# Six norms of a two-layer perceiver kernel: rows scaled by a diagonal matrix on TensorE

## The chip, the cores and the metric

The kernel runs on one core of a Trainium2 chip. The time is device microseconds (us) of one execution of the whole program, the median of several runs.

## The reference

The input `x` has 64 rows of 256 values; a context `ctx` has 6272 rows of 64. Six blocks follow each other, each reads the normed `x` and adds its result to `x`:

```python
def _layernorm(x, axis=-1, eps=1e-05):
    m = jnp.mean(x, axis=axis, keepdims=True)
    v = jnp.var(x, axis=axis, keepdims=True)
    return (x - m) / jnp.sqrt(v + eps)

x = x + _L0_xattn_ref(_layernorm(x), ctx_512, ...)   # a: 16 heads on the first 64 context rows, causal
x = x + _L0_attn_ref(_layernorm(x), ...)             # b: a gated projection, which norms its input once more
x = x + _L0_ffn_ref(_layernorm(x), ...)              # c: 8 experts with low-rank additions
x = x + _L1_xattn_ref(_layernorm(x), ctx_512, ...)   # d: 16 heads over all 6272 context rows
x = x + _L1_attn_ref(_layernorm(x), ...)             # e: 32 heads, causal
x = x + _L1_ffn_ref(_layernorm(x), ...)              # f: 32 experts, 8 of them per row
```

Block b norms its already normed input again: with `xn = (x - m) * rsqrt(v + eps)` the inner norm works on `xn`, and `xn` itself is added to the result.

## The kernel before

The kernel is written by hand, engine by engine: each engine has its own list of instructions in a fixed order, and they wait for each other through named semaphores (`ev("...")`, `then_inc`, `wait_ge`). An engine that waits holds up all that stands behind on its own list. `x` stays in the tile `res` (64 partitions x 256 columns, float32) from beginning to end. Block d is the long one: after its queries are made it goes through the 49 context tiles of 128 rows, in three units, with scores, exponentials, weighted sums and running sums of the denominators (about 105 to 250 us of the span). Blocks a, b, c lie ahead of it, e and f behind.

Each block begins with a norm, and each norm is the same chain over four engines:

- VectorE (`norm`, L654, and `norm_b`, L663): `bn_stats` and `bn_aggr` over the rows of `res` give mean and variance per row. L658 adds epsilon to the variance: `var_eps`, one column of 64 partitions, event "variance".
- GpSimd (`norm_scale`, L422): L426 raises `var_eps` to the power -0.5, one column (two in norm b), event "rstd".
- VectorE: L660 writes `nrm = (res - mean) * rstd`, 64x256, event "norm". Norm b writes two such copies: L671 into `nrm2`, with the rstd of both norms in one, for TensorE, and L673 into `nrm`, with the first norm's rstd, which L807 adds to `res`.
- TensorE (`turn_x`, L1078): L1085 transposes the two halves of 128 columns into PSUM (event `t_xT_psum`), followed by a few warm-up matmuls on ones (`keep_warm`, L1075).
- VectorE copies the transposed rows to `xT` (`turned_twice`, L698; in block b L804 with gamma and beta), from which the block's first matmuls read.

In GpSimd's list the powers stand at these places: norm a first, once the constants `cst` are loaded; then one long multiply of the context by the rotary cosines (L437), which waits for the loads `ctx` and `rope` and for both "a_shifted" events of block a's softmax (VectorE, L757); behind it the powers of b, c and d; then the queries' rotation and the sums of the probabilities of block d; last the powers of e and f. 

In TensorE's list, ahead of `turn_x` of a stand the start's warm-up matmuls and block a's key and value projections (L1153, L1156), behind it `mask_scores` (L1093) and the query projection (L1165). Between block a and `turn_x` of b stand `fold_keys(0)` and `(1)` (L1142), which wait for the load `wr`; ahead of `turn_x` of c `fold_keys(3)` and nine warm-up matmuls. Around `turn_x` of d stand the folds of the output weights (L1279), the transposes of the keys (L1237) and the first queries (L1302). On VectorE, behind `norm` in its list, come at once the steps that need its result: for d the copy to `xT` and then the keys' low parts (`keys_low`, L878).

Loads are all issued by the sync engine in a written order (`load`, L363); `cst` is the second, `x` the first.

Of the kernel before, what the change touches and what calls it, by code (L numbers as in the profile page):

```python
# [20 lines left out]
ALU = mybir.AluOpType  # L21
# [3 lines left out]
P = 128  # L25
S = 64
D = 256
DC = D // P
EPS = 1e-5
FMAX = float(np.finfo(np.float32).max)  # L30
# [26 lines left out]

C_ID, C_ADDA, C_CAPA, C_ADDE, C_CAPE, C_PAR, C_BLKA, C_BLKE, C_ROPE, C_ONE, C_NH = (
    0, 128, 192, 256, 320, 384, 386, 394, 410, 666, 667)
C_N = 672  # L60


def constants():

    c = np.zeros((P, C_N), np.float32)
    p = np.arange(P)
    row = p % S
    col = np.arange(S)
# [96 lines left out]


NORMS = ("a", "b", "c", "d", "e", "f")


def variances(t):  # L170

    return NORMS.index(t) + 1 + (t != "a")

W = dict(start=11, xT=3, d_xT=3, a_softmax=8, a_probs=2, a_o=2, a_oT=2, b_norm=4, b_gate=4, c_norm=9,
         max=2, d_norm=2, max_row=1, e_norm=5, e_xT=2, e_softmax=14, e_probs=1, e_o=2, e_oT=2, f_norm=11)
# [7 lines left out]
def build(nc, dram, out):  # L185
    with ExitStack() as ctx:
# [82 lines left out]

        cst = at("cst", R10, [P, C_N])  # L270
        res = at("res", R10 + C_N, [S, D])
        nrm = at("nrm", R10 + C_N + D, [S, D])
        nrm2 = at("nrm2", R10 + C_N + 2 * D, [S, D])
        e_bp = at("e_bp", R10 + C_N + 2 * D, [S, D])
        xT = at("xT", R10 + C_N + 3 * D, [P, DC, 2, S])
        vec = at("vec", VEC, [P, 512])
# [11 lines left out]
        warm_data = at("warm_data", R6 + 3240, [P, P], BF16)  # L288

        ident = cst[:, C_ID:C_ID + P]  # L290
        rope_q = cst[0:X_HALF, C_ROPE:C_ROPE + 4 * S].rearrange("p (n s) -> p n s", n=4)


# [2 lines left out]
        def cols(w, rows=P):  # L296
            used[0] += w
            assert used[0] <= 512
            return vec[0:rows, used[0] - w:used[0]]

        stats, mean_var, var_eps, rstd = cols(6, S), cols(2, S), cols(2, S), cols(2, S)
        qT = cols(DC * S).rearrange("p (c s) -> p c s", c=DC)
        row_max, row_sum, row_inv = cols(16), cols(16), cols(16)
        columns = cols(2 * DC + 4 + 2 * DC + DC * C_E)
# [37 lines left out]
        def link(eng, ins):  # L342

            eng.wait_ge(ev("dve_step"), mark(ins))
# [76 lines left out]
        def _(pool):  # L421
            def norm_scale(t):  # L422

                n = 2 if t == "b" else 1
                pool.wait_ge(ev("variance"), variances(t))
                pool.tensor_tensor(rstd[:, 0:n], var_eps[:, 0:n], cst[0:S, C_NH:C_NH + 1].broadcast_to([S, n]),  # L426
                                   ALU.pow).then_inc(ev("rstd"), 1)

            pool.memset(kv[:, :, L:L + 2], 1.0).then_inc(ev("kv_ones"), 1)
            loaded(pool, "cst")  # L430
# [220 lines left out]

        @block.vector
        def _(dve):
            def norm(t, src, dst):  # L654

                link(dve, dve.bn_stats(stats, src))
                link(dve, dve.bn_aggr(mean_var, stats))
                dve.tensor_scalar(var_eps[:, 0:1], mean_var[:, 1:2], EPS, None, ALU.add).then_inc(ev("variance"), 1)  # L658
                dve.wait_ge(ev("rstd"), 1 + NORMS.index(t))
                dve.tensor_scalar(dst, src, mean_var[:, 0:1], rstd[:, 0:1], ALU.subtract,  # L660
                                  ALU.mult).then_inc(ev("norm"), 1)

            def norm_b():  # L663

                link(dve, dve.bn_stats(stats, res[:, :]))
                link(dve, dve.bn_aggr(mean_var, stats))
                dve.tensor_scalar(var_eps[:, 0:1], mean_var[:, 1:2], EPS, None, ALU.add).then_inc(ev("variance"), 1)
                dve.tensor_scalar(var_eps[:, 1:2], mean_var[:, 1:2], 1.0 + EPS, EPS * EPS, ALU.mult,
                                  ALU.add).then_inc(ev("variance"), 1)
                dve.wait_ge(ev("rstd"), 1 + NORMS.index("b"))  # L670
                dve.tensor_scalar(nrm2[:, :], res[:, :], mean_var[:, 0:1], rstd[:, 1:2], ALU.subtract,  # L671
                                  ALU.mult).then_inc(ev("norm_b2"), 1)
                dve.tensor_scalar(nrm[:, :], res[:, :], mean_var[:, 0:1], rstd[:, 0:1], ALU.subtract,  # L673
                                  ALU.mult).then_inc(ev("norm"), 1)

            lh = L // 2
            sin = rope_sb[:, 0, :, :]
# [105 lines left out]


            loaded(dve, "x")
            norm("a", res[:, :], nrm[:, :])
            loaded(dve, "cst")
            for c in range(DC):
                key_blocks("a", c)
            value_blocks("a")  # L790
# [12 lines left out]
            for c in range(DC):  # L803
                dve.tensor_scalar(xT[:, c, 0, :], bank(0, S, c * S), gamma[:, c:c + 1], beta[:, c:c + 1],  # L804
                                  ALU.mult, ALU.add).then_inc(ev("b_xT"), 1)
            dve.wait_ge(ev("norm"), 1 + NORMS.index("b"))
            link(dve, dve.tensor_tensor(res[:, :], res[:, :], nrm[:, :], ALU.add))  # L807
            dve.wait_ge(ev("dt_exp"), 2)
            link(dve, dve.reciprocal(dt_inv, dt_sum))
            link(dve, dve.tensor_scalar(dt_w, dt_e, dt_inv, None, ALU.mult))  # L810
# [17 lines left out]
            ins = dve.tensor_tensor(res[:, :], bank(0, D, rows=slice(0, S)), res[:, :], ALU.add)  # L828
# [1 line left out]
            dve.wait_ge(ev("b_done"), 1)  # L830


            norm("c", res[:, :], nrm[:, :])
            turned_twice("c")
            rope_sin(1, 0)
            dve.wait_ge(ev("c_inh"), 1)
# [74 lines left out]
                                  ALU.subtract).then_inc(ev("q_low"), 1)  # L911


            norm("d", res[:, :], nrm[:, :])
            turned_twice("d", 5)
            for n in range(KEYS_FIRST, KEYS_FIRST + 4):
                keys_low(n)
# [103 lines left out]
            add_halves("d_added", UNITS * QT, SUM_BANK, False)  # L1021


            norm("e", res[:, :], nrm[:, :])
            loaded(dve, "ebias")
            link(dve, dve.tensor_tensor(res[:, :], res[:, :], e_bp[:, :], ALU.add))
            turned_twice("e")
# [6 lines left out]
            link(dve, dve.tensor_tensor(res[:, :], bank(2, D, rows=slice(0, S)), res[:, :], ALU.add))  # L1034


            norm("f", res[:, :], nrm[:, :])
            turned_twice("f")

            dve.wait_ge(ev("f_logits"), 1)  # L1040
# [12 lines left out]
            for u in range(F_STEPS):  # L1053
                b = u % 2
# [15 lines left out]
        def _(pe):  # L1070
# [4 lines left out]
                    pe.matmul(bank(b), warm_data[:, :], warm_data[:, :].unsqueeze(1).broadcast_to([P, BANK // P, P]),  # L1075
                              start=True, stop=True)

            def turn_x(t, src, norm, b=0, warm=(0, 7)):  # L1078

                if norm == "b":  # L1080
                    pe.wait_ge(ev("norm_b2"), 1)
                else:
                    pe.wait_ge(ev("norm"), 1 + NORMS.index(norm))
                for c in range(DC):
                    ins = pe.transpose(bank(b, S, c * S), src[:, c * P:(c + 1) * P], ident[0:S, 0:S])  # L1085
                ins.then_inc(ev(t + "_xT_psum"), 1)
                keep_warm(*warm)

# [63 lines left out]
            for c in range(DC):  # L1152
                ins = pe.matmul(bank(1, S, c * S), a_wkv[:, c * P:(c + 1) * P], a_ctx[:, 0, :],  # L1153
                                start=True, stop=True)
            ins.then_inc(ev("a_k_psum"), 1)
            pe.matmul(bank(2, D), a_ctx[:, :, :].rearrange("p e s -> p (e s)"), a_wkv[:, D:2 * D],  # L1156
                      start=True, stop=True).then_inc(ev("a_v_psum"), 1)
            loaded(pe, "cst")
            turn_x("a", nrm, "a")
            mask_scores("a")  # L1160
            loaded(pe, "awq")
            pe.wait_ge(ev("a_xT"), 1)
            for c in range(DC):
                for d in range(DC):
                    ins = pe.matmul(bank(3, S, c * S), a_wq[:, d, c * P:(c + 1) * P], xT[:, d, 0, :],  # L1165
                                    start=(d == 0), stop=(d == DC - 1))
# [5 lines left out]
            keep_warm(W["b_norm"], 0)  # L1172


            turn_x("b", nrm2, "b", warm=(W["xT"], 1))
            loaded(pe, "bw")
            pe.wait_ge(ev("b_xT"), DC)
            for e in range(2 * B_INNER // P):
                for d in range(DC):
                    ins = pe.matmul(bank(1, S, e * S), b_win[:, d, e * P:(e + 1) * P], xT[:, d, 0, :],  # L1180
                                    start=(d == 0), stop=(d == DC - 1))
# [12 lines left out]
            pe.wait_ge(ev("qk_fold"), 1)  # L1194
            fold_keys(3)
            keep_warm(W["c_norm"], 1)
            turn_x("c", nrm, "c", warm=(W["xT"], 1))
            pe.wait_ge(ev("c_xT"), 1)
            for d in range(DC):
                ins = pe.matmul(bank(1, C_E), xT[:, d, :, :].rearrange("p e s -> p (e s)"), c_wr[:, d, :],  # L1200
# [89 lines left out]
            keep_warm(W["d_norm"], 6)  # L1290


            turn_x("d", nrm, "d", 5, warm=(W["d_xT"], 7))
            fold_output(FOLDS_EARLY - 1)
            loaded(pe, "wq")
            pe.wait_ge(ev("d_xT"), 1)
# [197 lines left out]

            mask_scores("e")
            keep_warm(W["e_norm"], 0)
            turn_x("e", nrm, "e", warm=(W["e_xT"], 6))
            loaded(pe, "ew")
            pe.wait_ge(ev("e_xT"), 1)
            for name, b, col in (("k", 1, D), ("q", 3, 0)):  # L1500
# [10 lines left out]


            keep_warm(W["f_norm"], 5)
            turn_x("f", nrm, "f", warm=(W["xT"], 5))
            loaded(pe, "fwr")
            pe.wait_ge(ev("f_xT"), 1)
            for d in range(DC):
# [111 lines left out]
```

## Time and profile before

| | us |
|---|---|
| median of 3 runs | 301.0 |
| the runs | 300.8, 301.0, 305.06 |
| the profiled execution | 300.96 |
| its span, from first to last instruction | 299.2 |

All durations and moments below are of the profiled execution and count from the start of its span. Engines are named as the profile names them: PE is TensorE's matmuls, PEld its weight loads, DVE is VectorE, ACT ScalarE, POOL GpSimd. A row of a timeline has its start in us, its length in us, engine, line, operation, output and inputs, how many instructions are merged in it (x2), and in brackets how long the engine had been idle and what released it.

### The profile page before, as it was taken

The numbers are of one execution on the slowest core, as the hardware profiler recorded it, in microseconds if no ns is written. First come the engines' busy times: TensorE is split into PE (matmuls) and PEld (weight loads), VectorE is DVE, ScalarE is ACT, GpSimd is POOL, SyncE is SP. The second block draws the span as 40 slices with busy tenths as digits, with TensorE's granted clock in tenths as the row PEclk, the third lists the DMA queues.
The fourth block names the chain that finished last, engine by engine and source line by source line (L and its number), as shares of the span: only waits on it lengthen the run. The fifth ranks groups of instructions, "written<-read, shape, count | busy, mean of one in ns | idle before, by whom it ended". The sixth has DMA issues, their size and how long they took to land.

```text
span 299.2 us, 3989 instructions
## 1 busy us (share of the span) xinstructions
PE 275.2 (92%) x1518; PEld 154.2 (52%) x1518; DVE 171.9 (57%) x360; ACT 101.0 (34%) x187; POOL 88.6 (30%) x76
## 2 busy tenths in 40 slices
PE   8859999789979989999999997999999998999994
PEld 3326754449965456544555552474544454544441
DVE  2723768163644975875888884325574446765232
ACT  1311134376423433442444332444435520032110
POOL 1044000000006245766876864224243200000000
PEclk9995999999966999999999997999999999799999
DMA  5899999500000000029991000000000007000000
GB/s 151 306 422 410 431 426 421 223 0 1 2 0 0 2 0 0 3 74 438 321 246 37 0 0 0 2 0 1 0 2 1 0 0 291 0 2 0 0 2 9
DMA packets 5042, 31.61 MB, mean 106 GB/s; under 512 B 1088, under 2 KB 1536, under 8 KB 3264
## 3 DMA queue, kind: packets, MB, share of 16 engines
q1 hardware_dynamic: 5024, 31.36, 28.7%
q8 instruction: 12, 0.20, 0.3%
q14 instruction: 6, 0.05, 0.1%
HBM read 31.29 MB, written 0.07 MB: 105 GB/s over the span
## 4 chain that ended last, share of the span: by engine, by line
PE 72%; DVE 15%; DMA 5%; ACT 3%; SPq 2%; issue 1%; POOL 0%; DVEq 0%
PE ps L1394 16%; DVE key_max L937 9%; PE ps L1380 8%; PE ps L1364 6%; PE ps L1386 6%; DMA x_wkr<-x_wkr 5%; PE ps L1075 4%; PE ps L1534 3%; PE ps L1551 2%; PE ps L1302 2%; PE ps L1220 2%; PE ps L1142 2%; SPq L363 2%; PE ps L1279 2%; PE ps L1401 2%; PE ps L1322 2%
## 5 line engine op out<-in xcount | busy, mean ns | idle before, releaser
L456 POOL TENSOR_TENSOR den_pool<-den_pool,probs 128x512 f32<-128x512 f32 x54 | 69.5, 1288 | 48.7 <-ACT probs L615 44.1
L615 ACT ACTIVATE probs<-ps 128x512 f32<-128x512 f32 x98 | 54.2, 599 | 82.2 <-PE ps L1386 80.7
L937 DVE TENSOR_REDUCE key_max<-ps 128x1 f32<-128x484 f32 (+2 forms) x104 | 61.2, 651 | 23.2 <-PE ps L1364 22.8
L1394 PE MATMUL ps<-probs,kv 128*64 128x512 f32 x196 | 50.3, 624 | 0.0
L1364 PE MATMUL ps<-keys,q_hh 128*128 128x484 f32 (+2 forms) x104 | 39.5, 432 | 4.7 <-ACT keys L544 2.2
L1380 PE MATMUL ps<-q_hh,keys 128*128 128x512 f32 x98 | 40.8, 422 | 0.2 <-ACT probs L615 0.2
L1386 PE MATMUL ps<-q_lm,keys 66*128 66x512 f32 x98 | 38.5, 396 | 0.0
L950 DVE TENSOR_TENSOR ps<-ps,probs 128x512 f32<-128x512 f32 x33 | 23.1, 700 | 23.0 <-ACT probs L615 21.3
L1364 PEld LDWEIGHTS ps<-keys,q_hh 128*128 128x128 f32 x104 | 19.1, 197 | 23.9 <-DVE key_max L937 16.2
L1075 PE MATMUL ps<-warm_data 128*128 128x512 bf16 x99 | 29.3, 426 | 1.1 <-DVE warm_data L782 1.1
L1380 PEld LDWEIGHTS ps<-q_hh,keys 128*128 128x128 f32 x98 | 18.5, 189 | 16.3 <-issue 11.7
L426 POOL TENSOR_TENSOR vec<-vec,cst 64x1 f32<-64x1 f32 (+1 forms) x6 | 3.4, 568 | 75.2 <-DVE vec L658 71.3
L1394 PEld LDWEIGHTS ps<-probs,kv 128*64 128x64 f32 x196 | 12.3, 139 | 23.2 <-ACT probs L615 13.2
L1386 PEld LDWEIGHTS ps<-q_lm,keys 66*128 66x128 f32 x98 | 18.6, 190 | 2.5 <-DVE q_lm L967 0.2
L878 DVE TENSOR_TENSOR keys<-ps,keys 64x512 fp32r<-64x512 f32 (+1 forms) x13 | 8.3, 651 | 15.7 <-ACT keys L541 15.6
L1075 PEld LDWEIGHTS ps<-warm_data 128*128 128x128 bf16 x99 | 9.3, 106 | 13.0 <-issue 6.1
L1534 PE MATMUL ps<-l_gu,xT 128*64 128x384 f32 x64 | 11.9, 497 | 0.0
L541 ACT ACTIVATE keys<-ps 66x512 fp32r<-66x512 f32 (+1 forms) x13 | 7.3, 562 | 9.8 <-PE ps L1237 9.7
L1064 DVE COPY f_midT<-ps 96x256 f32<-96x256 f32 x8 | 3.4, 421 | 12.3 <-PE ps L1544 12.3
L437 POOL TENSOR_TENSOR kv<-ctx_sb,rope_sb 128x3136 f32<-128x3136 f32 x1 | 6.1, 6116 | 14.0 <-DMA rope_sb<-rope 14.0
L1279 PE MATMUL ps<-x_wo,x_kckv 128*64 128x256 f32 x64 | 9.6, 424 | 0.0
L1142 PE MATMUL ps<-x_wkr,x_wqr 64*96 64x64 f32 x64 | 6.9, 279 | 2.8 <-DMA x_wkr<-x_wkr 2.8
(236 smaller groups left out, 317.8 us busy)
## 6 DMA issues: line engine op xcount, KB each, us to landing
l_gu<-c_gu SPq DMA_DIRECT2D x2, 2048.0 KB, 20.4
l_gu<-f_gu SPq DMA_DIRECT2D x1, 3072.0 KB, 11.5
l_down<-f_down SPq DMA_DIRECT2D x1, 3072.0 KB, 27.6
l_gu<-f_gu SPq DMA_DIRECT2D x1, 2112.0 KB, 8.5
l_down<-c_down SPq DMA_DIRECT2D x1, 2048.0 KB, 24.1
x_wq<-x_wq SPq DMA_DIRECT2D x1, 2048.0 KB, 27.2
x_wo<-x_wo SPq DMA_DIRECT2D x1, 2048.0 KB, 33.5
ctx_sb<-ctx SPq DMA_DIRECT2D x1, 1568.0 KB, 9.1
```

Of the source, the lines that this page charges most:

```text
L456: pool.tensor_tensor(acc, acc, probs[:, (UNIT_BASE[u] + t) % PROBS, :], ALU.add).then_inc(ev(done), 1)
L615: act.activation(probs[:, n % PROBS, :], bank(SCORE_BANK[n % 3], GQ), ACT.Exp).then_inc(ev("probs"), 1)
L937: dve.tensor_reduce(key_max[:, UNIT_GROUP[u], j, k:k + 1], bank(MAX_BANK[n % 3], b - a), AX, ALU.max).then_inc(ev("key_max"), 1)
L950: dve.tensor_tensor(dst, acc, probs[:, (UNIT_BASE[u] + t) % PROBS, :], ALU.add).then_inc(ev(done), 1)
L1075: pe.matmul(bank(b), warm_data[:, :], warm_data[:, :].unsqueeze(1).broadcast_to([P, BANK // P, P]), start=True, stop=True)
L1142: ins = pe.matmul(bank(QK_BANK[n], L, h * L, rows=slice(0, X_HALF)), x_wqr[r, h, half * X_HALF:(half + 1) * X_HALF], x_wkr[r, h, :], start ...
L1279: ins = pe.matmul(bank(FOLD_BANK[n], D, h * D, rows=slice(half * L, half * L + L)), x_kckv[:, 2 * n + h, :], x_wo[:, 2 * n + h, :], start= ...
L1364: pe.matmul(bank(MAX_BANK[n % 3], b - a), q_hh[:, g * GQ + j * P:g * GQ + (j + 1) * P], keys[:, a:b], start=True, stop=True).then_inc(ev(" ...
L1380: pe.matmul(bank(SCORE_BANK[n % 3], GQ), keys[:, at_k:at_k + P], q_hh[:, g * GQ:(g + 1) * GQ], start=True, stop=False)
L1386: pe.matmul(bank(SCORE_BANK[n % 3], GQ), keys1[0:L + 2, at_k:at_k + P], low_queries(u)[0:L + 2, :], start=False, stop=True).then_inc(ev("s ...
L1394: pe.matmul(bank(ACC_BANK[u], GQ, rows=slice((t % 2) * L, (t % 2) * L + L)), kv[:, UNIT_FIRST[u] + t, 0:L], probs[:, (UNIT_BASE[u] + t) % ...
L1534: ins = pe.matmul(bank(2 + u % 2, 4 * F_I, rows=slice(e * S, e * S + S)), xT[:, d, 0, :], l1_gu[:, d, 2 * u + e, :], start=(d == 0), stop= ...
```

## The change

A row norm can be put as a product: transposed and scaled rows are `centred^T x diag(rstd)`. The changed kernel centres the rows on VectorE without scaling them and lets TensorE multiply them by a 64x64 matrix that has rstd on its diagonal, where it multiplied by the identity before. The matrix is made by a power over a full 64x64 tile: VectorE writes `var_eps` as `off_diag * variance + eps`, where `off_diag` is a new block of the constants (half of the largest float32 everywhere but on the diagonal, where it is zero; norm b adds it without the product), and GpSimd raises all 64 columns to -0.5. Away from the diagonal the base is about 1e38 and its power about 1e-19, next to nothing beside the diagonal. Both the centring and the power hang on the statistics alone, so neither waits for the other.

VectorE now waits for the constants in norm a ahead of the variance. Norm b keeps its first rstd apart (`var_in`, `rstd`, one column, raised behind the diagonal), and folds the scaling of `nrm` into the addition to `res`. `nrm2` is gone; two tiles of 64x64, `diag` and `var_eps`, are new; the constants grow from 672 to 736 columns. The power for a norm also waits until TensorE has read the diagonal of the norm before. The diff:

```diff
-C_N = 672
+C_OFF = 668
+C_N = 736
@@ constants()
+    c[0:S, C_OFF:C_OFF + S] = FMAX / 2 * (1.0 - np.eye(S))
@@ build()
+        diag = at("diag", WORK + 1664, [S, S])
+        var_eps = at("var_eps", WORK + 1728, [S, S])
+        off_diag = cst[0:S, C_OFF:C_OFF + S]
@@ GpSimd
             def norm_scale(t):
 
-                n = 2 if t == "b" else 1
-                pool.wait_ge(ev("variance"), variances(t))
-                pool.tensor_tensor(rstd[:, 0:n], var_eps[:, 0:n], cst[0:S, C_NH:C_NH + 1].broadcast_to([S, n]),
-                                   ALU.pow).then_inc(ev("rstd"), 1)
+                n = NORMS.index(t) + 1
+                pool.wait_ge(ev("variance"), n)
+                if n > 1:
+                    pool.wait_ge(ev(NORMS[n - 2] + "_xT_psum"), 1)
+                pool.tensor_tensor(diag[:, :], var_eps[:, :], cst[0:S, C_NH:C_NH + 1].broadcast_to([S, S]),
+                                   ALU.pow).then_inc(ev("norm_diag"), 1)
+                if t == "b":
+                    pool.wait_ge(ev("var_in"), 1)
+                    pool.tensor_tensor(rstd[:, 0:1], var_in[:, :], cst[0:S, C_NH:C_NH + 1],
+                                       ALU.pow).then_inc(ev("rstd"), 1)
@@ VectorE
-            def norm(t, src, dst):
-
-                link(dve, dve.bn_stats(stats, src))
-                link(dve, dve.bn_aggr(mean_var, stats))
-                dve.tensor_scalar(var_eps[:, 0:1], mean_var[:, 1:2], EPS, None, ALU.add).then_inc(ev("variance"), 1)
-                dve.wait_ge(ev("rstd"), 1 + NORMS.index(t))
-                dve.tensor_scalar(dst, src, mean_var[:, 0:1], rstd[:, 0:1], ALU.subtract,
-                                  ALU.mult).then_inc(ev("norm"), 1)
+            def norm(t):
 
                 link(dve, dve.bn_stats(stats, res[:, :]))
                 link(dve, dve.bn_aggr(mean_var, stats))
+                if t == "a":
+                    loaded(dve, "cst")
+                dve.tensor_scalar(var_eps[:, :], off_diag, mean_var[:, 1:2], EPS, ALU.add,
                                   ALU.add).then_inc(ev("variance"), 1)
+                dve.tensor_scalar(nrm[:, :], res[:, :], mean_var[:, 0:1], None, ALU.subtract).then_inc(ev("norm"), 1)
+
+            def norm_b():
+
+                link(dve, dve.bn_stats(stats, res[:, :]))
+                link(dve, dve.bn_aggr(mean_var, stats))
+                dve.tensor_scalar(var_in[:, :], mean_var[:, 1:2], EPS, None, ALU.add).then_inc(ev("var_in"), 1)
+                link(dve, dve.tensor_scalar(var_in2[:, :], mean_var[:, 1:2], 1.0 + EPS, EPS * EPS, ALU.mult, ALU.add))
+                dve.tensor_scalar(var_eps[:, :], off_diag, var_in2[:, :], None, ALU.add).then_inc(ev("variance"), 1)
+                dve.tensor_scalar(nrm[:, :], res[:, :], mean_var[:, 0:1], None, ALU.subtract).then_inc(ev("norm"), 1)
@@ block b, behind the two b_xT instructions
+            dve.wait_ge(ev("rstd"), 1)
             dve.wait_ge(ev("norm"), 1 + NORMS.index("b"))
-            link(dve, dve.tensor_tensor(res[:, :], res[:, :], nrm[:, :], ALU.add))
+            link(dve, dve.scalar_tensor_tensor(res[:, :], nrm[:, :], rstd[:, 0:1], res[:, :], ALU.mult, ALU.add))
@@ TensorE
-            def turn_x(t, src, norm, b=0, warm=(0, 7)):
-
-                if norm == "b":
-                    pe.wait_ge(ev("norm_b2"), 1)
-                else:
-                    pe.wait_ge(ev("norm"), 1 + NORMS.index(norm))
+            def turn_x(t, b=0, warm=(0, 7)):
+
+                pe.wait_ge(ev("norm"), 1 + NORMS.index(t))
+                pe.wait_ge(ev("norm_diag"), 1 + NORMS.index(t))
                 for c in range(DC):
-                    ins = pe.transpose(bank(b, S, c * S), src[:, c * P:(c + 1) * P], ident[0:S, 0:S])
+                    ins = pe.matmul(bank(b, S, c * S), nrm[:, c * P:(c + 1) * P], diag[:, :], start=True, stop=True)
                 ins.then_inc(ev(t + "_xT_psum"), 1)
```

## Rows read from the trace of the kernel before

**Rows 1.** The page: busy time by engine; the granted clock in 40 slices.
```profile
PE 275.2 (92%) x1518; PEld 154.2 (52%) x1518; DVE 171.9 (57%) x360; ACT 101.0 (34%) x187; POOL 88.6 (30%) x76
...
PEclk9995999999966999999999997999999999799999
```

**Rows 2.** The chain of waits around norm d: start us, us, what.
```profile
64.12 0.15 DVE vec L658
...
64.34 0.55 POOL vec L426
...
64.92 0.42 DVE nrm L660
...
65.38 0.33 PE ps L1085 x2
```

**Rows 3.** GpSimd's groups by shape: count, busy us, mean ns, idle before.
```profile
L456 POOL TENSOR_TENSOR den_pool<-den_pool,probs 128x512 f32<-128x512 f32 x54 | 69.5, 1288 | 48.7 <-ACT probs L615 44.1 <-POOL den_pool L456 0.5
...
L426 POOL TENSOR_TENSOR vec<-vec,cst 64x1 f32<-64x1 f32 x5 | 2.7, 542 | 75.2 <-DVE vec L658 71.3 <-DMA cst<-cst 3.8
...
L426 POOL TENSOR_TENSOR vec<-vec,cst 64x2 f32<-64x2 f32 x1 | 0.7, 697 | 0.0
```

**Rows 4.** The timeline around norm b.
```profile
19.32 6.12 POOL L437 TENSOR_TENSOR kv<-ctx_sb,rope_sb 128x3136 f32<-128x3136 f32 x1 [14.01 <-DMA rope_sb<-rope]
...
20.15 0.14 DVE L667 TENSOR_SCALAR vec<-vec 64x1 f32<-64x1 f32 x1
20.22 0.14 DVE L668 TENSOR_SCALAR vec<-vec 64x1 f32<-64x1 f32 x1
...
25.41 0.70 POOL L426 TENSOR_TENSOR vec<-vec,cst 64x2 f32<-64x2 f32 x1
...
27.30 0.47 PE L1085 MATMUL ps<-cst,nrm 64*128 64x64 f32 x2
```

**Rows 5.** The timeline around norm a and behind it.
```profile
4.77 0.55 POOL L426 TENSOR_TENSOR vec<-vec,cst 64x1 f32<-64x1 f32 x1 [3.85 <-DMA cst<-cst]
...
6.98 0.28 PE L1085 MATMUL ps<-cst,nrm 64*128 64x64 f32 x2
...
7.19 1.13 PE L1093 MATMUL ps<-cst 128*128 128x512 f32 x2
...
8.86 1.08 PE L1165 MATMUL ps<-xT,a_wq 128*128 128x64 f32 x8 [0.55 <-DVE xT L702]
...
13.38 0.42 DVE L757 TENSOR_TENSOR sc_a<-sc_a,vec 128x256 f32<-128x256 f32 x1
```

**Rows 6.** The timeline around norm c.
```profile
38.68 0.14 DVE L658 TENSOR_SCALAR vec<-vec 64x1 f32<-64x1 f32 x1
...
39.48 0.40 DVE L660 TENSOR_SCALAR nrm<-res,vec 64x256 f32<-64x256 f32 x1 [0.65 <-POOL vec L426]
...
41.01 0.34 PE L1085 MATMUL ps<-cst,nrm 64*128 64x64 f32 x2
```

**Rows 7.** The timeline of TensorE ahead of norm a's transposes.
```profile
6.03 0.63 PE L1153 MATMUL ps<-a_ctx,a_wkv 64*128 64x64 f32 x4
6.49 0.65 PE L1156 MATMUL ps<-a_wkv,a_ctx 64*128 64x256 f32 x2
```

**Rows 8.** Stretches: width, TensorE busy (instructions), mean granted clock, DMA share, GB/s.
```profile
19.10:21.80 2.70, 0.00 (x0) 1.00 1.02 420
22.00:31.00 9.00, 9.00 (x56) 0.62 1.02 409
...
84.00:96.00 12.00, 11.28 (x55) 0.57 0.00 0
183.00:188.00 5.00, 5.00 (x13) 0.66 0.00 0
255.00:260.00 5.00, 5.00 (x18) 0.66 0.00 0
```

More of the change, by code:

```diff
@@ L167 @@
 NORMS = ("a", "b", "c", "d", "e", "f")
-def variances(t):
-    return NORMS.index(t) + 1 + (t != "a")
 W = dict(start=11, xT=3, d_xT=3, a_softmax=8, a_probs=2, a_o=2, a_oT=2, b_norm=4, b_gate=4, c_norm=9,
@@ L272, in build @@
         nrm = at("nrm", R10 + C_N + D, [S, D])
-        nrm2 = at("nrm2", R10 + C_N + 2 * D, [S, D])
+        diag = at("diag", WORK + 1664, [S, S])
+        var_eps = at("var_eps", WORK + 1728, [S, S])
         e_bp = at("e_bp", R10 + C_N + 2 * D, [S, D])
@@ L299, in cols @@
             return vec[0:rows, used[0] - w:used[0]]
-        stats, mean_var, var_eps, rstd = cols(6, S), cols(2, S), cols(2, S), cols(2, S)
+        stats, mean_var, var_in, var_in2, rstd = cols(6, S), cols(2, S), cols(1, S), cols(1, S), cols(1, S)
         qT = cols(DC * S).rearrange("p (c s) -> p c s", c=DC)
@@ L653, in _ @@
         def _(dve):
-            def norm(t, src, dst):
-                link(dve, dve.bn_stats(stats, src))
+            def norm(t):
+                link(dve, dve.bn_stats(stats, res[:, :]))
                 link(dve, dve.bn_aggr(mean_var, stats))
-                dve.tensor_scalar(var_eps[:, 0:1], mean_var[:, 1:2], EPS, None, ALU.add).then_inc(ev("variance"), 1)
-                dve.wait_ge(ev("rstd"), 1 + NORMS.index(t))
-                dve.tensor_scalar(dst, src, mean_var[:, 0:1], rstd[:, 0:1], ALU.subtract,
-                                  ALU.mult).then_inc(ev("norm"), 1)
+                if t == "a":
+                    loaded(dve, "cst")
+                dve.tensor_scalar(var_eps[:, :], off_diag, mean_var[:, 1:2], EPS, ALU.add,
+                                  ALU.add).then_inc(ev("variance"), 1)
+                dve.tensor_scalar(nrm[:, :], res[:, :], mean_var[:, 0:1], None, ALU.subtract).then_inc(ev("norm"), 1)
             def norm_b():
@@ L666, in norm_b @@
                 link(dve, dve.bn_aggr(mean_var, stats))
[L667 to L674, printed above, removed]
+                dve.tensor_scalar(var_in[:, :], mean_var[:, 1:2], EPS, None, ALU.add).then_inc(ev("var_in"), 1)
+                link(dve, dve.tensor_scalar(var_in2[:, :], mean_var[:, 1:2], 1.0 + EPS, EPS * EPS, ALU.mult, ALU.add))
+                dve.tensor_scalar(var_eps[:, :], off_diag, var_in2[:, :], None, ALU.add).then_inc(ev("variance"), 1)
+                dve.tensor_scalar(nrm[:, :], res[:, :], mean_var[:, 0:1], None, ALU.subtract).then_inc(ev("norm"), 1)
             lh = L // 2
@@ L785, in _ @@
             loaded(dve, "x")
-            norm("a", res[:, :], nrm[:, :])
-            loaded(dve, "cst")
+            norm("a")
             for c in range(DC):
@@ L830, in _ @@
             dve.wait_ge(ev("b_done"), 1)
-            norm("c", res[:, :], nrm[:, :])
+            norm("c")
             turned_twice("c")
@@ L911, in queries_low @@
                                   ALU.subtract).then_inc(ev("q_low"), 1)
-            norm("d", res[:, :], nrm[:, :])
+            norm("d")
             turned_twice("d", 5)
@@ L1021, in _ @@
             add_halves("d_added", UNITS * QT, SUM_BANK, False)
-            norm("e", res[:, :], nrm[:, :])
+            norm("e")
             loaded(dve, "ebias")
@@ L1034, in _ @@
             link(dve, dve.tensor_tensor(res[:, :], bank(2, D, rows=slice(0, S)), res[:, :], ALU.add))
-            norm("f", res[:, :], nrm[:, :])
+            norm("f")
             turned_twice("f")
@@ L1158, in _ @@
             loaded(pe, "cst")
-            turn_x("a", nrm, "a")
+            turn_x("a")
             mask_scores("a")
@@ L1172, in _ @@
             keep_warm(W["b_norm"], 0)
-            turn_x("b", nrm2, "b", warm=(W["xT"], 1))
+            turn_x("b", warm=(W["xT"], 1))
             loaded(pe, "bw")
@@ L1196, in _ @@
             keep_warm(W["c_norm"], 1)
-            turn_x("c", nrm, "c", warm=(W["xT"], 1))
+            turn_x("c", warm=(W["xT"], 1))
             pe.wait_ge(ev("c_xT"), 1)
@@ L1290, in _ @@
             keep_warm(W["d_norm"], 6)
-            turn_x("d", nrm, "d", 5, warm=(W["d_xT"], 7))
+            turn_x("d", 5, warm=(W["d_xT"], 7))
             fold_output(FOLDS_EARLY - 1)
@@ L1496, in _ @@
             keep_warm(W["e_norm"], 0)
-            turn_x("e", nrm, "e", warm=(W["e_xT"], 6))
+            turn_x("e", warm=(W["e_xT"], 6))
             loaded(pe, "ew")
@@ L1513, in _ @@
             keep_warm(W["f_norm"], 5)
-            turn_x("f", nrm, "f", warm=(W["xT"], 5))
+            turn_x("f", warm=(W["xT"], 5))
             loaded(pe, "fwr")
```

## Prediction

> **What bounds the kernel now.** I read the page first: TensorE is busy for 92% of the span [rows 1], so anything that makes it stand still is paid in full unless something else was late anyway. Then I looked for places where it does stand still. The chain of waits around the fourth norm (d) shows one of the six [rows 2]: statistics, variance, GpSimd's power, VectorE's scaled copy, two transposes, one after the other with only hand-off gaps of 0.02 to 0.07 us. The reader is to see that GpSimd stands in this chain itself: though the page gives it 30% of the span, here nothing runs beside it. So the question is what that one GpSimd instruction costs when it has 64 columns in place of one. Last I read GpSimd's groups with shapes kept apart, the timelines of the norms that have other covers (a, b, c), and the granted clock by stretches.
>
> **The price that decides.** The power of a 64x1 tile takes 542 ns (five of them), that of a 64x2 tile 697 ns (one, in norm b) [rows 3]. The second column thus costs 697 - 542 = 155 ns. An add of 512 columns costs 1288 ns [rows 3], at most 2.5 ns per column. The trace has no power of 64 columns, so I bound it:
> - from below by adds: 0.54 + 63 x 0.0025 = 0.70 us;
> - by the measured second column: 0.542 + 63 x 0.155 = 10.3 us;
> - from above, were each column as dear as the whole first instruction, 64 x 0.542 = 34.7 us; the 64x2 row speaks against it, since it would then be 1.08 us.
>
> I take 10.3 us: it is the only pair of rows of the same operation. The 155 ns hang on one instruction that ran directly behind another; that it is no effect of that place I take from its own start and end, which leave it room of its own: it starts at 25.41 [rows 4], when the long multiply before it ends (19.32 + 6.12 = 25.44).
>
> The Trainium skill ("GPSIMD Engine Reference", section 3.1) gives two-input elementwise work on GpSimd about 2.6 cycles per element and core, 2.2 ns at its 1.2 GHz. The add's 2.5 ns agrees, the power's 155 ns does not; by that rule the new power would be 0.7 us, which is the first rival below.
>
> **Part by part.** Norm d [rows 2]. Before: the variance starts at 64.12, the transposes at 65.38, 1.26 us later. After: the variance instruction writes 64x64. From 0.15 us for one column and 0.42 us for 256 [rows 2] I estimate 0.15 + 63 x 0.27/255 = 0.22 us. Hand-off 0.07, power 10.3, hand-off 0.05: 10.6 us. The centring (0.42 us) starts right behind the variance and lies wholly under the power. Norm d loses 10.6 - 1.26 = 9.4 us. What queues behind: on TensorE the matmuls wait for the diagonal in order, so the folds, key transposes and queries behind them stand too; on VectorE the copy to xT waits for those matmuls, with the keys' low parts behind it; ScalarE has nothing that TensorE has not made. No work fills the gap. Norms e and f repeat this chain with the same instructions and the same 1.26 us; d stands for the three: 9.4 us each.
>
> Norm a [rows 5]. The power starts when the constants land (4.77). They grow from 672 to 736 columns, and VectorE's variance now reads them too: 0.2 us for the larger load (between nothing and a tenth of the 4.8 us that they took, 0.5), and 0.3 us for variance and hand-off; so it runs from 5.2 to 15.5. Before, the transposes came at 6.98 because TensorE was late, and behind them 1.1 us of mask matmuls covered the copy until 8.86. After, transposes at 15.6, masks to 17.0, the queries' matmuls at 17.0 in place of 8.86: +8.1 us.
>
> Norm b [rows 4]. Before, GpSimd was late: a 6.12 us multiply stood ahead of the power, which started 5.1 us after the variance was ready (20.36). That multiply also needs both "a_shifted" steps, the last of which ends at 13.80 [rows 5] and moves to 21.9, so it ends at 28.0. The variance was started at 20.15; with its two extra small instructions it is ready about 0.6 us later, at 28.8 with a's delay. Power to 39.1, matmuls at 39.2 in place of 27.30: 11.9 us, of which 8.1 are a's. So b adds 3.8 us. The wait for the load before fold_keys(0) (2.7 us without a matmul) is swallowed in a's delay; that is inside these times. The removed second scaled copy and the late rstd power (0.54 us behind the diagonal) are off this path: VectorE needs rstd only behind the two b_xT instructions.
>
> Norm c [rows 6]. TensorE came to the transposes at 41.01, 1.1 us later than the rows were ready, behind warm-up matmuls. After: 38.68 + 0.22 + 0.09 + 10.3 + 0.05 = 49.3: +8.3 us.
>
> Sum of the waits: 8.1 + 3.8 + 8.3 + 3 x 9.4 = 48.4 us.
>
> **Matmul for transpose.** A 64x64 transpose leaves one record, a float32 matmul of the same shape two: four records fill 6.03 to 6.49, 0.46 us, for two matmuls [rows 7]; the two transposes hold the engine from 6.98 to 7.19, 0.21 us [rows 5]. So +0.25 us per norm, six times: 1.5 us. It eats most of what leaving out the scaled copy (0.42 + 0.05 us, [rows 2]) could bring.
>
> **The clock.** TensorE works at two levels, and a gap can send it to the lower. After 2.7 us without a matmul the stretch that follows has a mean granted clock of 0.62 [rows 8], and the page's clock row shows slices of 5 and 6 [rows 1]. Out of the mean clocks of the four stretches, half-clock time is 2 x (1 - mean) x width: 6.8, 10.3, 3.4 and 3.4 us, mean 6.0; where matmuls bound, half of that is lost, 3.0 us. Six gaps of 8 to 10 us would make 18 us. Two such stretches (6.8 after b's wait for a load, 3.4 in e, together 5.1 lost) are there already: 12.9 new. I take 10, since in a and b VectorE, ScalarE and loads set part of the pace. Bounds: nothing, if the clock came back at once, and 6 x 5.15 - 5.1 = 26, if each gap brought the longest stretch. The Trainium skill ("TensorE: Matmul & The Clock Gate", Part 1) says that an idle array falls to 1.2 GHz; the trace agrees with its slices at half clock.
>
> Together 48.4 + 1.5 + 10 = 59.9 us on top of the profiled execution's own 300.96 us (span 299.2 and 1.8 around it), which is the median 301.0 within 0.1: 361 us.
>
> **The rivals.**
> 1. *The power is cheap by the column* (not slower, the other side). If the second column was dear only by its small shape, the instruction takes 0.70 us. Then d, e and f change by +0.07 (variance) + 0.16 (power) - 0.47 (scaled copy) + 0.25 (matmul), nothing; a, b and c, where TensorE was late anyway, by +0.25 each. Total 302 us. For it: GpSimd's adds are that cheap. Against it: 155 ns. It decides as long as a column costs under about 25 ns: at that price d, e, f lose 3 x 1.6 and a, b, c some 0.5 each beyond their slack of about 1.1, with the 0.8 above near 7 us, 2%.
> 2. *The columns are partly cheap* (a loop that is filled better over 64 columns than over two, 25 to 110 ns each). At half the price, 78 ns, the power is 5.4 us and each term falls by 4.9: d, e, f 4.5 each, c 3.4, a 3.2; b's power then starts with the multiply's old end, 25.44, and b adds 0.4. 20.5 + 1.5 + 7 for the clock: 330 us. For it: the 155 ns may hold latency that a long loop hides. Against it: nothing in the trace shows such filling.
> 3. *The gaps cost no clock*: 48.4 + 1.5 = 351 us, still slow; with the longest low stretches everywhere 377.
> 4. *Faster by over 2%* would want the power off the chain altogether and 6 us of gain; all that is removed from six norms is under 3 us.
>
> **How the numbers follow.** The slope of 155 ns holds: 0.70 (its own range 350 to 375, predicted 361). Partly cheap: 0.16 (307 to 345). Cheap: 0.11 (299 to 306). Above 375: 0.03. To leave out no more than 2 in 10 the range runs from 318 (inside rival 2) to 375: 0.70 + 0.13. Faster by over 2% (about what a measurement of this kernel can tell from no change) 0.02, within 2% 0.10, slower 0.88.
>
> **What would show it.** In the profile after, GpSimd's group 64x64 at line of the power: near 10.3 us each is right, 0.7 or 5 are rivals 1 and 2. TensorE's gap before the two matmuls of d, e, f 9 to 10 us, of c near 8, of b near 8, of a near 8; the centring under the power; the clock row at 5 behind each gap; turn-matmuls as four records. The prediction is wrong if the power is under 8 us, or if the low clock costs under 4 or over 16 us.

## The result, and the profile after

The changed kernel takes 378.28 us (median of 4 runs, 374.22 to 379.31) against 300.9 us before; the ratio is 1.259, 95% interval 1.251 to 1.267. The forecast was 361 us in a range of 318 to 375: the direction, the price of the power and the waits hold; the size missed by 17 us and the range by 3, and the term of the clock is what missed. Executions of the kernel before run from 294 to 308 us by how long its matmuls stay at the lower clock, so every ratio here compares the faster executions of both kernels, while a median without a ratio is of all runs. (The description of the change ahead calls `var_eps` a product; the diff shows a sum, `off_diag + variance + eps`. It changes no number.)

The page of the changed kernel answers to [rows 1]:

```profile
span 376.0 us, 4025 instructions
...
PE 300.6 (80%) x1530; PEld 172.5 (46%) x1530; DVE 171.8 (46%) x360; ACT 101.1 (27%) x187; POOL 149.3 (40%) x77
...
PEclk9579559689955777999999999899999985796899
...
POOL diag L426 14%; PE ps L1393 12%; DVE key_max L938 6%; PE ps L1379 6%; PE ps L1363 5%; PE ps L1385 4%; PE ps L1533 3%; POOLq L182 3%; PE ps L1301 3%; PE ps L1219 2%; PE ps L1076 2%; PE ps L1278 2%; PE ps L1550 2%; PE ps L1179 2%; PE ps L1084 2%
```

TensorE fell from 92% to 80% of the span. GpSimd's power, which was not worth 1% of the chain of waits, now leads it with 14%, and 3% more stand under its sequencer, POOLq. The clock row has fives where nines stood.

GpSimd's groups with the shapes apart, to be held against [rows 3]:

```profile
L426 POOL TENSOR_TENSOR diag<-var_eps,cst 64x64 f32<-64x64 f32 x6 | 63.4, 10562 | 85.7 <-DVE var_eps L664 85.1 <-DVE var_eps L674 0.6
```

The chain of waits around norm d, which answers to [rows 2]:

```profile
97.28 0.43 DVE vec L660
...
97.95 0.26 DVE var_eps L664
...
98.27 10.57 POOL diag L426
...
108.98 1.08 PE ps L1084 x4
110.07 1.40 PE ps L1076 x3
111.46 1.91 PE ps L1278 x8
113.37 3.61 PE ps L1301 x16
```

From the variance's start to the matmuls it is 108.98 - 97.95 = 11.03 us where it was 1.26. Everything behind it is slow too: 16 of the queries' matmuls take 3.61 us, where in the chain before 16 took 1.93:

```profile
67.48 1.93 PE ps L1302 x16
```

The timeline around norms a and b, against [rows 5] and [rows 4]:

```profile
5.11 10.52 POOL L426 TENSOR_TENSOR diag<-var_eps,cst 64x64 f32<-64x64 f32 x1 [4.19 <-DVE var_eps L664]
...
15.78 1.08 PE L1084 MATMUL ps<-diag,nrm 64*128 64x64 f32 x4 [8.34 <-POOL diag L426]
...
25.39 6.13 POOL L441 TENSOR_TENSOR kv<-ctx_sb,rope_sb 128x3136 f32<-128x3136 f32 x1 [9.76 <-DVE sc_a L758]
...
32.13 10.57 POOL L426 TENSOR_TENSOR diag<-var_eps,cst 64x64 f32<-64x64 f32 x1 [0.61 <-DVE var_eps L674]
...
42.85 1.08 PE L1084 MATMUL ps<-diag,nrm 64*128 64x64 f32 x4 [8.89 <-POOL diag L426]
```

In a the gap lies between 7.4 and 15.8; in b the long multiply now waits for block a's softmax, as worked out ahead. Last the stretches behind the six gaps, after a first row that is the gap of a itself (width, TensorE busy, mean granted clock, DMA share, GB/s; compare [rows 8]):

```profile
8.00:15.50 7.50, 0.00 (x0) 0.63 0.97 340
15.80:24.00 8.20, 7.82 (x22) 0.52 1.00 414
42.80:58.00 15.20, 15.15 (x63) 0.51 0.83 351
71.20:79.00 7.80, 7.75 (x25) 0.55 0.01 2
109.00:126.00 17.00, 17.00 (x81) 0.50 0.00 0
314.10:324.00 9.90, 9.89 (x34) 0.50 0.00 0
345.70:352.00 6.30, 6.30 (x23) 0.56 0.00 0
```

The clock goes to its lower level, 1.2 GHz, inside the gap (0.63 on average over a's), and stays there for 6 to 17 us after work has begun again (0.50 to 0.56 in the rows behind). To count the matmuls at the lower level, the span is cut into stretches of 1 us, and 2 x (1 - granted clock) x TensorE's busy time is added up: 23.6 us in the kernel before, 75.0 us in the changed one, 61.8 of them behind the six gaps.

**Where 76.8 us of span went.** Waits, by the starts of the norm's work on TensorE: a 15.78 - 6.98 = 8.8; b, from the addition to `res` to the matmuls, 12.4 - 8.3 = 4.1; c 11.0 - 2.3 = 8.7; d, e, f 9.8 each. Together 51.0. The remaining 25.8 us are in the main matmuls at the lower clock: half of the 51.4 us that came to be there is 25.7, the four slow records of each norm among them. That the two agree to 0.1 us is in part luck. A pair of matmuls costs 1.08 us where the transposes cost 0.33, of which the halves hold only 0.54; the other 0.2 us per norm, 1.3 in all, must fit in too, so that about 24.5 us of the halves were lost.

### The profile page after: what moved, and what is told of

Read it like the earlier page. It is cut to its first block, busy times and chain, and to the rows that moved or that the text cites. A ratio compares the mean times of both kernels' runs of the same rounds, so it can differ in the third digit from the quotient of the medians.

```text
span 376.0 us, 4025 instructions
## 1 busy us (share of the span) xinstructions
PE 300.6 (80%) x1530; PEld 172.5 (46%) x1530; DVE 171.8 (46%) x360; ACT 101.1 (27%) x187; POOL 149.3 (40%) x77
## 4 chain that ended last, share of the span: by engine, by line
PE 61%; POOL 14%; DVE 11%; issue 6%; POOLq 3%; ACT 3%; DMA 1%; SPq 0%; DVEq 0%
POOL diag L426 14%; PE ps L1393 12%; DVE key_max L938 6%; PE ps L1379 6%; PE ps L1363 5%; PE ps L1385 4%; PE ps L1533 3%; POOLq L182 3%; PE ps L1301 3%; PE ps L1219 2%; PE ps L1076 2%; PE ps L1278 2%; PE ps L1550 2%; PE ps L1179 2%; PE ps L1084 2%
## 5 line engine op out<-in xcount | busy, mean ns | idle before, releaser
L426 POOL TENSOR_TENSOR diag<-var_eps,cst 64x64 f32<-64x64 f32 x6 | 63.4, 10562 | 85.7 <-DVE var_eps L664 85.1
L1084 PE MATMUL ps<-diag,nrm 64*128 64x64 f32 x24 | 6.5, 424 | 57.3 <-POOL diag L426 57.3
L1084 PEld LDWEIGHTS ps<-diag,nrm 64*128 64x128 f32 x24 | 5.5, 319 | 60.0 <-issue 60.0
L1076 PE MATMUL ps<-warm_data 128*128 128x512 bf16 x99 | 32.0, 458 | 1.1 <-DVE warm_data L783 1.1
L1363 PEld LDWEIGHTS ps<-keys,q_hh 128*128 128x128 f32 x104 | 19.0, 196 | 24.0 <-DVE key_max L938 16.3
L703 DVE COPY xT<-ps 128x256 f32<-128x256 f32 x5 | 2.1, 425 | 54.5 <-PE ps L1084 54.5
L1379 PEld LDWEIGHTS ps<-q_hh,keys 128*128 128x128 f32 x98 | 18.4, 189 | 16.3 <-issue 11.6
L1076 PEld LDWEIGHTS ps<-warm_data 128*128 128x128 bf16 x99 | 9.6, 110 | 15.2 <-issue 8.7
L1533 PE MATMUL ps<-l_gu,xT 128*64 128x384 f32 x64 | 13.1, 539 | 0.0
L545 ACT ACTIVATE keys<-ps 66x512 fp32r<-66x512 f32 (+1 forms) x13 | 7.3, 563 | 15.7 <-PE ps L1236 15.7
```

The lines of the kernel that those rows point to most:

```text
L426: pool.tensor_tensor(diag[:, :], var_eps[:, :], cst[0:S, C_NH:C_NH + 1].broadcast_to([S, S]), ALU.pow).then_inc(ev("norm_diag"), 1)
L1084: ins = pe.matmul(bank(b, S, c * S), nrm[:, c * P:(c + 1) * P], diag[:, :], start=True, stop=True)
L1363: pe.matmul(bank(MAX_BANK[n % 3], b - a), q_hh[:, g * GQ + j * P:g * GQ + (j + 1) * P], keys[:, a:b], start=True, stop=True).then_inc(ev(" ...
L1379: pe.matmul(bank(SCORE_BANK[n % 3], GQ), keys[:, at_k:at_k + P], q_hh[:, g * GQ:(g + 1) * GQ], start=True, stop=False)
L1533: ins = pe.matmul(bank(2 + u % 2, 4 * F_I, rows=slice(e * S, e * S + S)), xT[:, d, 0, :], l1_gu[:, d, 2 * u + e, :], start=(d == 0), stop= ...
```

## The experiments

**1. What a power costs by the column** (`sweep`).

```diff
             norm_scale("f")
+            for k, (big, rows, n) in enumerate(sizes):       # 1, 2, 3, 4, 8, 16, 32 columns, then 16 three ways
+                pool.tensor_tensor(sweep_out[0:rows, 0:n], src[0:rows, 0:n],
+                                   cst[0:rows, C_NH:C_NH + 1].broadcast_to([rows, n]), ALU.pow)
```

> The kernel before, with powers of 1, 2, 3, 4, 8, 16 and 32 columns at the end of GpSimd's list, where it idles, then 16 columns on 16 and on 128 partitions, then 16 columns of the base 1.7e38. Theory (a fixed price and one per column): 0.54, 0.70, 0.86, 1.0, 1.7, 2.9 and 5.5 us, a line of 0.157 to 0.16 us per column that the 10.56 us of 64 columns continue; 16 columns cost 2.9 us whatever the partitions and the base. Rival (the large bases off the diagonal take a slow path, and ordinary values are cheap): 16 ordinary columns under 1.5 us, 16 large ones near 3. The whole time stays near 301 us.

GpSimd's groups by shape in this run:

```profile
L490 POOL TENSOR_TENSOR sweep_out<-sweep_big,cst 64x16 f32<-64x16 f32 x1 | 2.9, 2888 | 0.1
L490 POOL TENSOR_TENSOR sweep_out<-sweep_in,cst 128x16 f32<-128x16 f32 x1 | 2.9, 2917 | 0.1
L490 POOL TENSOR_TENSOR sweep_out<-sweep_in,cst 16x16 f32<-16x16 f32 x1 | 2.9, 2885 | 0.1
L490 POOL TENSOR_TENSOR sweep_out<-sweep_in,cst 64x1 f32<-64x1 f32 x1 | 0.5, 543 | 0.1
L490 POOL TENSOR_TENSOR sweep_out<-sweep_in,cst 64x16 f32<-64x16 f32 x1 | 2.9, 2889 | 0.1
L490 POOL TENSOR_TENSOR sweep_out<-sweep_in,cst 64x2 f32<-64x2 f32 x1 | 0.7, 697 | 0.1
...
L490 POOL TENSOR_TENSOR sweep_out<-sweep_in,cst 64x32 f32<-64x32 f32 x1 | 5.4, 5409 | 0.1
```

A line: 154 ns for the second column, (2889 - 543)/15 = 156 up to 16, (5409 - 2889)/16 = 157.5 up to 32, and (10562 - 5409)/32 = 161 up to the changed kernel's 64. Neither the number of partitions nor the base matters: at 16 columns, 16, 64 and 128 partitions take 2885 to 2917 ns, a base of 1.7e38 2888. There is no cheaper long loop up to 64 columns. So the two rivals in which columns are cheap are out.

**2. The form without the power's price** (`mult`).

This kernel leaves out rstd: its rows are scaled by a constant, 0.02.

```diff
-                pool.tensor_tensor(diag[:, :], var_eps[:, :], cst[0:S, C_NH:C_NH + 1].broadcast_to([S, S]),
-                                   ALU.pow).then_inc(ev("norm_diag"), 1)
+                pool.tensor_tensor(diag[:, :], ident[0:S, 0:S], cst[0:S, C_N - 1:C_N].broadcast_to([S, S]),
+                                   ALU.mult).then_inc(ev("norm_diag"), 1)
```

> The changed kernel with GpSimd's 64x64 power replaced by a 64x64 multiply of the identity by 0.02 in the same place, under the same waits: rstd is left out, so the rows are centred and scaled by a constant (b's one-column power stays). Theory (the power's price is all that makes the changed kernel slow): the multiply takes 0.2 to 0.3 us and the time is 300 us, 297 to 304. Rival (the form around the power costs something of its own): over 307 us.

The ratio to the kernel before is 1.012 (1.001 to 1.023), the medians 307.0 against 303.12, the profiled execution 300.87 us with a span of 299.1. The chain around norm d:

```profile
64.17 0.26 DVE var_eps L665
64.43 0.07 issue
64.50 0.34 POOL diag L427
64.84 0.14 issue
64.97 0.63 PE ps L1085 x4
```

0.80 us from the variance to the matmuls, less than the 1.26 before, and at full clock the four records cost 0.63 us where two transposes cost 0.33 [rows 2]. In span nothing of the 76.8 us is left (299.1 against 299.2): they come with the power. A small price of the form itself can hide in this: the profile has 16.9 us of matmuls at the lower clock where that of the kernel before has 23.6, which by halves is worth 3.3 us, and the ratio leaves room for 0.1 to 2.3%.

**3. The diagonal made from one column** (`column`).

```diff
+                pool.tensor_tensor(rstd[:, 0:n], var_eps[:, 0:n], cst[0:S, C_NH:C_NH + 1].broadcast_to([S, n]), ALU.pow)
@@ VectorE, behind the centring
+                dve.wait_ge(ev("rstd"), 1 + NORMS.index(t))
+                dve.tensor_scalar(diag[:, :], ident[0:S, 0:S], rstd[:, 0:1], None, ALU.mult).then_inc(ev("norm_diag"), 1)
```

> The changed kernel with the power back on one column (two in norm b), and the 64x64 diagonal made of it by VectorE as identity times rstd, with the centring under the power. Theory: per norm the scaled copy (0.41 us) leaves the chain, the diagonal (0.22 us) comes in, and the matmuls cost 0.25 us more than transposes: within 2 us of the kernel before, 299 to 303 us. Rival (matmul by a diagonal brings a gain of its own once the power is cheap): under 298 us.

Ratio 1.004 (0.996 to 1.012), medians 308.67 against 303.12: no difference of 2%, and none that the interval tells from nothing. The chain around norm d has 71.02 to 72.25, 1.23 us in place of 1.26:

```profile
71.02 0.16 DVE var_eps L656
71.17 0.07 issue
71.24 0.60 POOL vec L424
71.84 0.02 issue
71.86 0.26 DVE diag L661
72.12 0.14 issue
72.25 0.63 PE ps L1080 x4
```

What leaving the scaled copy out saves, the diagonal and the second pair of records take back.

**4. The same waits with TensorE kept busy** (`warm`).

```diff
-b_norm=4, c_norm=9, d_norm=2, e_norm=5, f_norm=11
+b_norm=46, c_norm=50, d_norm=54, e_norm=54, f_norm=60, a_norm=38
+            keep_warm(W["a_norm"], 7)
             turn_x("a")
```

> The changed kernel with warm-up matmuls of ones filling TensorE's six gaps (38, 46, 50, 54, 54 and 60 ahead of norms a to f). Theory (the waits for the powers cost 51 us, and most of the other 26 us are matmuls at the lower clock behind the gaps): the granted clock stays at 1.00 through the gaps, the waits stay, and the time falls by 18 to 23 us, to 355 to 360 us. Rival (the 26 us are the new form itself: four records in place of two, later starts, loads that collide): the time stays over 370 us or rises, since the warm-up matmuls add work.

353.71 us (352.86 to 354.82), ratio 1.171 (1.162 to 1.181): 24.6 us less than the changed kernel, although TensorE does 271 matmuls more. Four of the six gaps, now filled, and what runs in them:

```profile
7.00:16.00 9.00, 8.87 (x43) 1.00 0.96 346
29.70:40.00 10.30, 10.30 (x49) 1.00 1.03 431
50.80:62.00 11.20, 11.20 (x54) 1.00 0.45 179
86.00:98.00 12.00, 12.00 (x58) 1.00 0.00 0
```

From the variance to the matmuls the norms wait as long as they did, within 0.2 us in a to e; in f it is 11.8 us in place of 11.0, as the added matmuls end late there. The lower clock behind the gaps is gone (17.0 us of matmuls at it in the whole span, where the changed kernel has 75.0). Half of this difference would be 29.0 us, and 23.4 came back in span. Of the 5.6 us between, 0.8 are the late end in f; where the others went is not shown, and it may be that matmuls at half speed were in part hidden behind other engines. This splits the loss: some 24 us are clock, the rest is nearly all waiting.

**5. A single gap, in two places** (`gap_d`, `gap_f`). Now the disputed term, what the clock costs behind a gap.

```diff
                 pool.wait_ge(ev("variance"), variances(t))
+                if t == "d":        # "f" in gap_f
+                    pool.tensor_tensor(gap[0:S, :], cst[0:S, C_ONE:C_ONE + 1].broadcast_to([S, S]),
+                                       cst[0:S, C_NH:C_NH + 1].broadcast_to([S, S]), ALU.pow).then_inc(ev("gap"), 1)
```

> The kernel before with one more 64-column power (into a spare tile) on GpSimd ahead of norm d's one-column power, nothing else. Theory (a gap costs its wait and the matmuls at the lower clock behind it, and how much the latter is hangs on the work that follows: the changed kernel lost 8.2 us between d and e beside the wait): 10.6 + 7 to 8, 318 to 320 us where before is 301. Rival (a gap alone brings one low stretch of the mean length of 6 us, as the prediction had it, and the long ones come only of six gaps in a row): 10.6 + 3, 314 us.

> The same with the added power ahead of norm f's alone. Theory: 10.6 + 2 us (the changed kernel lost 2.5 us behind f beside the wait), 313 to 314 us where before is 301, so some 5 us less than the same gap at d. Rival (each gap costs the same): the same time as with the gap at d.

`gap_d` has a median of 321.84 us (ratio 1.060, 1.049 to 1.072) and `gap_f` of 316.96 us, where before is 299.8. The profiled execution of `gap_d`, 319.16 us, met the theory's number and would have misled: by stages, from one norm's matmuls to the next, the stage from c to d grew by 10.5 us (34.9 against 24.4), the power's price, but that from d to e only by 2.3 (189.5 against 187.2). The other 5.4 us lie between b and c (19.1 against 13.7), ahead of the gap, where nothing was changed. In `gap_f` the stage behind f grew by 2.0 (29.8 against 27.8). So in these two profiles each gap cost 2 us of clock, and my theory of what hangs on the following work fell.

**6. Is it chance?** (`after_again`, `gap_cdef`, `gap_d_again`, `gap_cd`). The first is the changed kernel unaltered, the third `gap_d` unaltered, the others add the power ahead of c, d, e, f and of c, d (each then also waits for the added power before it):

```diff
-                if t == "d":
+                if t in "cdef":     # "cd" in gap_cd
```

> The changed kernel once more, unaltered, for a second profile. With the gap at d alone only 4.7 us of matmuls ran at the lower clock behind it, in the changed kernel's profile 17.0 us. Theory (how long the lower level stays after a gap differs from one execution to the next, as it does behind the kernel's own wait for a load, 6.8 us in one profile and 20.5 in another): at least one of the six stretches (7.4, 14.9, 7.0, 17.0, 9.9, 5.6 us under matmuls) differs by over 3 us, with the sum near 60 to 75. Rival (the lengths are fixed by what the kernel does): all six within 1 us.

> The kernel before with the added 64-column power ahead of the norms c, d, e and f, four gaps, the form of the norms as before. Waits: 9.4 in c (TensorE came 1.1 us late there) and 10.5 in d, e, f, 41 us. Theory (each gap behaves as it does alone, about 2 us of lost clock each): the stages behind the gaps grow by 2 to 2.5 us each, 8 to 10 in all. Rival (gaps that follow each other make the stretches longer): 3.6, 8.2, 3.0 and 2.5 us as in the changed kernel, 17 in all.

> The kernel with the one gap at d once more, for a second profile. Theory (a single gap at d brings a short stretch because none came shortly before): again 4 to 6 us of matmuls at the lower clock directly behind the gap, and the stage from d to e 2 to 3 us longer than before's 187.2. Rival (the first profile was chance): 14 to 17 us, and the stage 8 us longer.

> The added power ahead of c and d only. Theory (the gap at c, 38 us before, is what makes the stretch behind d long): 16 us under matmuls behind d, and the stage from d to e 7 to 8 us longer than 187.2 (no gap at e here). Rival (it takes all the gaps, or chance decides): 5 us and 2 to 3 us longer.

The first 17.3 us behind the gap at d, as the stretches have them, in the order `gap_d`, `gap_d_again`, `gap_cd`, `gap_cdef`; and the changed kernel's second profile from 109.6 on:

```profile
81.70:99.00 17.30, 17.28 (x144) 0.86 0.01 1
```
```profile
75.70:93.00 17.30, 17.25 (x95) 0.56 0.00 0
```
```profile
90.30:107.60 17.30, 17.22 (x144) 0.86 0.01 1
```
```profile
88.20:105.50 17.30, 17.29 (x90) 0.53 0.00 0
```
```profile
109.60:127.00 17.40, 17.38 (x84) 0.50 0.00 0
```

In the same width 144 instructions ran where the clock came back soon and 90 to 95 where it didn't (84 in 17.4 us of the changed kernel). Matmuls at the lower level directly behind d, and what the stage from d to e lost beside the wait at e:

| run | at the lower level, us | stage d to e beyond 187.2, us |
|---|---|---|
| gap_d | 4.7 | 2.3 |
| gap_d_again | 15.2 | 6.0 |
| gap_cd | 4.7 | 2.1 |
| gap_cdef | 16.3 | 18.0 - 10.5 = 7.5 |
| the changed kernel | 17.0 | 17.9 - 9.8 = 8.1 |
| after_again | 17.2 | 18.1 - 9.8 = 8.3 |

The same program, run twice, gave 4.7 and 15.2 us, so that a gap at c makes the stretch behind d long is wrong too (`gap_cd` has the short one). The changed kernel's two profiles agree within 1 us in all six stretches (8.4, 15.7, 7.4, 17.2, 9.9, 5.6 us in the second, by the same sum over 1 us): there my theory of chance got nothing. What decides between the short and the long stretch stays open; shown is that the same gap has both, and what each costs.

The kernel before has the same trait, which must be known to read its times: behind its own wait for a load, ahead of `fold_keys(0)`, 6.8 us of matmuls run at the lower clock in its profile (span 299.2) and 20.5 in the profile of `sweep` (span 305.1), which differs from it only at the end of GpSimd's list, and its runs go from 294 to 308 us.

**7. The clock bought back in the kernel before** (`fill`, `fill2`). Its four low stretches lie behind waits of its own. `fill2` has six more warm-up matmuls at one place.

```diff
-max=2, e_norm=5, e_xT=2
+max=2, e_norm=9, e_xT=4, b_load=12, max_first=9, last_row=7     # max=8 in fill2
+            keep_warm(W["b_load"], 3)
             fold_keys(0)
@@
+            keep_warm(W["max_first"], 3)
             pe.wait_ge(ev("q_high_twice"), 1)
@@
+                        if u == 1:
+                            pe.wait_ge(ev("ctx_un"), 1)
+                            keep_warm(W["last_row"], 0)
                         max_row(u + 1)
```

> The kernel before with warm-up matmuls in the waits behind which its own four low stretches lie: 12 ahead of fold_keys(0), 9 ahead of the first maxima, 7 ahead of the last max row, and 4 and 2 more around norm e. Theory (the clock term can be bought back where a gap is filled): up to half of the 23.9 us of low stretches, so 8 to 12 us less, 289 to 293 us where before is 301, with a granted clock near 1.00 throughout. Rival (the stretches come elsewhere instead, or the added matmuls are late themselves): 298 us or more.

> The kernel before with the warm-up matmuls of fill and six more ahead of the first max row, where fill's profile still has 1.4 us without a matmul and a stretch of 3.4 us at the lower clock behind it. Theory: that stretch goes, 1 to 2 us less than fill, 293 to 295 us. Rival (the added matmuls run late, or the stretch comes elsewhere): the same as fill, 295 to 297.

`fill`: 295.77 us (294.65 to 297.61) against 299.8, ratio 0.990 (0.985 to 0.995). `fill2`: 294.71 us against 300.3, ratio 0.995 (0.987 to 1.003). Two stretches of `fill`, with the places that ran slow in [rows 8]:

```profile
19.00:30.00 11.00, 10.24 (x79) 1.00 1.02 413
82.00:95.00 13.00, 12.48 (x84) 1.00 0.00 0
```

Matmuls at the lower level fell from 23.6 to 10.2 us in `fill` and to 3.4 in `fill2`, whose profile spans 292.4 us. So `fill` is 1% faster than the kernel before, less than the 8 to 12 us that I expected: three stretches of 3.4 us were left or came at other places, and the kernel before has runs in which it is fast by itself (294.2). `fill2`, which fills more, is told neither from the kernel before nor from `fill`, so the gain is small at best.

## Why the prediction missed, step by step

- **The price of 64 columns** (10.3 us from one pair of rows): right, 10.56. The 155 ns hung on one instruction, and the eight sizes from 1 to 64 columns confirmed them. The Trainium skill ("GPSIMD Engine Reference", section 3.1) gives about 2.6 cycles per element for two-input work. The add is near that (1288 ns for 512 columns, 2.5 ns each); the power is not, its 157 ns per column being, at the page's 1.2 GHz, an estimate of 188 cycles. The measurement decides.
- **The waits** (48.4 us): right, 51.0. In b to f each term came out 0.3 to 0.4 us over: the power took 0.26 us more than forecast, the variance 0.26 us in place of 0.22, the hand-off to TensorE 0.14 in place of 0.05. For a the 8.1 us were counted at the queries' matmuls and the 8.8 at the norm's; at the norm's the prediction's own times give 15.6 - 6.98 = 8.6. The queries' matmuls came at 18.66 in place of 8.86, 9.8 us later, since the mask matmuls between took 2.07 us at the lower clock in place of 1.13. b's cover went as worked out, c's slack too.
- **Matmul for transpose** (1.5 us): right at full clock, 0.63 against 0.33 us per norm; in the changed kernel each pair ran at the lower level, 1.08 us, most of which belongs to the next term.
- **The clock** (10 us): this step failed. It took for each gap the mean of the four low stretches of before, 6.0 us, and then cut the 12.9 us to 10 because other engines set part of the pace. What ran at the lower level behind the six gaps was 7.4, 14.9, 7.0, 17.0, 9.9 and 5.6 us, and half of what was added is 25.7 us, about what the span lacks beside the waits; `warm` gave 24.6 back. That is over the 16 us which the prediction itself had named as a sign of being wrong. It also named an upper bound, 26 us, and closed the range at 375 all the same, 2 us below what that bound gave. That the bound came so near is luck: it takes the longest stretch of before, 10.3 us, for every gap, and two were longer (14.9 and 17.0) while four were shorter. The error was to size the new stretches by the mean of four, 3.4 to 10.3 us long, from a single profile, and to let the chances cut the bound. That wider gaps bring longer stretches is not shown: the four of before followed waits of 0.8 to 2.8 us, and the wait for the load, 2.8 us in one profile and 2.7 in another, had 6.8 us behind it in the one and 20.5 in the other.
- **The rivals**: cheap and partly cheap columns are excluded by `sweep`, a gap without clock by `warm`, and a gain by `column`, in which the idea of the change stands without its price and brings nothing.

## What to carry to other kernels

Price an operation at its new shape by the difference of two shapes, not by the instruction's time at one: the price of one column, 0.54 us, did not show that each further one costs 155 ns. When a change opens gaps on TensorE, charge the matmuls behind each gap at half speed for a while. The longest low stretch of one profile is no bound (10.3 us before, 17.0 after, 20.5 in another profile), so leave the range open to longer ones. Then test by filling the gap with dummy matmuls: that separates most of the waiting from the clock in one run, if the filling ends before the wait does.

## What the runs showed of the hardware

- GpSimd's power costs 0.39 us and 0.155 to 0.161 us per column, at 16 columns alike on 16 to 128 partitions and for a base of 1.5 as for 1.7e38; a 64x64 multiply takes 0.325 us.
- The clock falls within a gap (0.63 on average over 7.5 us of a's) and comes back late; how late was not the same for the same program, 4.7 and 15.2 us of matmuls behind one and the same gap. The Trainium skill ("TensorE: Matmul & The Clock Gate", Part 1) has the idle array go to 1.2 GHz, which the row of a's gap bears out.
- A kernel with waits of its own on TensorE can have a spread of its own, 294 to 308 us here; with the waits filled it was 294.65 to 297.61 us in six runs of `fill`, though 292.23 to 301.62 in twelve of `fill2`.
